# Multiplying a zero tile on TensorE ahead of five early waits

### What is the reference?

```python
# _L0_xattn_ref: cross attention, query = layernorm(x)
attn = jnp.einsum('bsd,bqd->bsq', context, query)
attn = jax.nn.leaky_relu(attn, negative_slope=0.1)
attn = l2norm(attn, axis=2)
a = jax.nn.softmax(jnp.swapaxes(attn, 1, 2) * smooth, axis=2)
weighted_ctx = jnp.einsum('bqs,bsd->bqd', a, context)
cat = jnp.concatenate([query, weighted_ctx], axis=2)
h = jnp.tanh(cat @ W_lin + b_lin)
g = jax.nn.sigmoid(cat @ W_gate + b_gate)
return query * g + h * (1.0 - g)
...
# _L0_ffn_ref: base layer plus the two chosen of 8 low-rank updates
base_out = x_flat @ weight.T + bias
logits = x_flat @ gate_w.T + gate_b
...
xA = jnp.einsum('nd,erd->ner', x_flat, lora_A)
delta_all = jnp.einsum('ner,eor->neo', xA, lora_B)
...
x = x + jnp.tanh(g_xattn[0]) * _L0_xattn_ref(_layernorm(x, axis=-1), ctx_1024, ...)
x = x + jnp.tanh(g_ffn[0]) * _L0_ffn_ref(_layernorm(x, axis=-1), ...)
# then layer 1 (a decayed sum over ctx; 8 experts of 128 x 512 x 128), layers 2 and 3
```

### What does the change do?

TensorE gets 11 matmuls of the zero tile (128x512, float16) ahead of the first transpose, 4 ahead of gates_x, 6 ahead of the first transpose for f0 and 4 more once that norm's variance is there, and 3 ahead of the first low-rank transpose. The zero tile is written by VectorE as its first instruction, and no longer by GpSimd; TensorE begins on it without waiting for GpSimd's constants, for which it then waits before the first transpose.

```diff
-FILLERS = {("turn", ("f2", 0)): [(3, None, 0)], ...
+FILLERS = {("turn", ("a0", 0)): [(11, None, 0)], ("gates_x", 0): [(4, None, 0)], ("turn", ("f0", 0)): [(6, None, 0), (4, "var_ready", norm_no("f0"))], ("lora", 0): [(3, None, 0)],
+            ("turn", ("f2", 0)): [(3, None, 0)], ...
...
             g.memset(ONES[:, :], 1.0)
-            g.memset(ZERO[:, :], 0.0)
...
             part1, stats_at, gate2_at, weight3 = ([None] * TT for _ in range(4))
+            V.memset(ZERO[:, :], 0.0).then_inc(EV["zeros_ready"], 1)
             decay = mark(V.memset(DECAY[:, :], 0.9))
...
-            pe.wait_ge(EV["constants"], 2)
+            pe.wait_ge(EV["zeros_ready"], 1)
             for step, k in ORDER:
                 if (step, k) in FILLERS:
                     fillers(step, k)
+                if (step, k) == ("turn", ("a0", 0)):
+                    pe.wait_ge(EV["constants"], 2)
```

More of the change, by code:

```diff
@@ L323 @@
         FILL_NO[_tile] = _filled[_tile[0]]
-FILLERS = {("turn", ("f2", 0)): [(3, None, 0)], ("turn", ("f2", 1)): [(3, None, 0)], ("turn_h", 0): [(7, "u2_used", TT), (7, "fp4_scaled", 2 * TT)], ("turn", ("a3", 0)): [(4, None, 0)],
+FILLERS = {("turn", ("a0", 0)): [(11, None, 0)], ("gates_x", 0): [(4, None, 0)], ("turn", ("f0", 0)): [(6, None, 0), (4, "var_ready", norm_no("f0"))], ("lora", 0): [(3, None, 0)],
+            ("turn", ("f2", 0)): [(3, None, 0)], ("turn", ("f2", 1)): [(3, None, 0)], ("turn_h", 0): [(7, "u2_used", TT), (7, "fp4_scaled", 2 * TT)], ("turn", ("a3", 0)): [(4, None, 0)],
             ("turn_p3", 0): [(4, None, 0)], ("turn", ("f3", 0)): [(5, None, 0)], ("logits3", 0): [(2, None, 0)], ("turn_f3", (0, 0)): [(2, None, 0)]}
@@ L429, in flamingo_core @@
             "x_loaded", "ctxT_loaded", "ctx_loaded", "vec_loaded", "bias_loaded", "qrows_loaded", "x_stored",
-            "constants", "rows_zeroed", "bias_high", "bias_ready", "ctxT_high", "ctxT_low", "ctx_one_high", "ctx_one_low", "kv_ready",
+            "constants", "zeros_ready", "rows_zeroed", "bias_high", "bias_ready", "ctxT_high", "ctxT_low", "ctx_one_high", "ctx_one_low", "kv_ready",
             "rec_ready", "rec_copied", "gate_tanh", "normed", "ctx_normed", "nT_high", "nT_evacuated", "qT_high", "qT_low", "qT_whole",
```

### Where does the old version spend its time?

One profiled execution on the slowest core, in us unless ns is written; L12 is line 12 of the kernel. 1 busy time (PEld: TensorE's weight loads), 2 busy tenths in 40 slices (PEclk: granted clock), 3 DMA queues, 4 the chain that ended last, 5 costly groups with the idle time before them and its releaser, 6 DMA issues.

```text
span 127.1 us, 2776 instructions; the slowest of 8 cores (125.5 to 127.1 us)
## 1 busy us (share of the span) xinstructions
PE 98.8 (78%) x985; PEld 75.8 (60%) x985; DVE 102.9 (81%) x330; ACT 79.5 (63%) x178; POOL 16.5 (13%) x42
## 2 busy tenths in 40 slices
PE   0062880559699999999997977979888978788992
PEld 0041540427399999999765867969764436354481
DVE  3476779988799999996677889999888995767871
ACT  4238849176579866492389799998373571373550
POOL 6242001102210000000300000000012002204900
PEclk9999999999999999999999999999999999999999
DMA  6799999999300000000000000000000000000001
GB/s 94 142 265 284 307 317 343 332 300 345 156 0 0 0 5 0 0 0 8 0 0 0 5 0 5 0 5 0 0 5 3 0 0 0 3 0 0 5 0 41
DMA packets 3281, 9.44 MB, mean 74 GB/s; under 512 B 500, under 2 KB 1268, under 8 KB 3268
## 3 DMA queue, kind: packets, MB, share of 16 engines
q1 hardware_dynamic: 3268, 9.26, 24.7%
HBM read 9.13 MB, written 0.13 MB: 73 GB/s over the span
## 4 chain that ended last, share of the span: by engine, by line
PE 49%; DVE 30%; issue 7%; ACT 7%; DMA 3%; POOL 1%; SPq 0%; DVEq 0%; ACTq 0%
PE bank L1325 9%; PE bank L1182 6%; PE bank L1196 5%; PE bank L1184 5%; PE bank L1183 5%; DVE experts L1083 3%; DMA ctx_turned<-ctx_turned_dram 3%; DVE experts L1087 3%; PE bank L1335 3%; PE bank L1362 2%; PE bank L1206 2%; PE bank L1475 2%; PE bank L1390 2%; DVE weights_lo L912 2%; PE bank L1346 2%
## 5 line engine op out<-in xcount | busy, mean ns | idle before, releaser
L657 ACT ACTIVATE hidden<-bank,vectors 128x256 f32<-128x256 f32 x32 | 12.3, 483 | 5.9 <-PE bank L1184 5.9
L1196 PE MATMUL bank<-identity,normed 128*128 128x128 f32 x14 | 4.2, 344 | 11.4 <-DVE normed L902 11.0
L1325 PE MATMUL bank<-experts,hidden 128*128 128x128 f32 x96 | 12.4, 279 | 0.0
L1325 PEld LDWEIGHTS bank<-experts,hidden 128*128 128x128 f32 x96 | 11.7, 192 | 0.1
L550 POOL TENSOR_TENSOR tail_rstd<-tail_var_eps,minus_half 128x2 f32<-128x2 f32 x6 | 4.1, 697 | 49.7 <-DVE tail_var_eps L873 49.7
L1196 PEld LDWEIGHTS bank<-identity,normed 128*128 128x128 f32 x14 | 2.1, 152 | 13.7 <-issue 6.8
L1087 DVE TENSOR_TENSOR experts<-experts 128x1024 f16<-128x1024 f32 (+1 forms) x9 | 9.7, 1099 | 0.6 <-ACT experts L688 0.6
L1206 PE MATMUL bank<-zeros 128*128 128x512 f16 x37 | 9.5, 379 | 0.2 <-DVE fp_hidden L804 0.2
L1182 PE MATMUL bank<-qT_hi,experts_in_hi 128*128 128x256 f16 x32 | 8.7, 273 | 0.7 <-DVE qT_lo L761 0.7
L681 ACT ACTIVATE experts<-bank 128x512 f32<-128x512 f32 x16 | 8.7, 601 | 0.3 <-PE bank L1362 0.2
L1183 PE MATMUL bank<-qT_hi,experts_in_lo 128*128 128x256 f16 x32 | 8.7, 273 | 0.0
(11 more groups left out here) (275 smaller groups left out, 315.4 us busy)
## 6 DMA issues: line engine op xcount, KB each, us to landing
experts<-experts_dram SPq DMA_DIRECT2D x8, 512.0 KB, 13.3
weights_stage<-weights_dram SPq DMA_DIRECT2D x3, 512.0 KB, 8.3
weights_stage<-weights_dram SPq DMA_DIRECT2D x1, 832.0 KB, 19.2
weights_stage<-weights_dram SPq DMA_DIRECT2D x1, 640.0 KB, 19.0
fp_weight_rows<-fp_rows_dram SPq DMA_DIRECT2D x1, 576.0 KB, 17.5
weights_stage<-weights_dram SPq DMA_DIRECT2D x1, 424.0 KB, 5.7
weights_stage<-weights_dram SPq DMA_DIRECT2D x1, 196.0 KB, 18.4
bias_rows<-bias_rows_dram SPq DMA_DIRECT2D x1, 131.2 KB
```

Of the source, the lines that this page charges most:

```text
L657: z = a.activation(HF[:, k % NH, i * T:(i + 1) * T], b[:, i * T:(i + 1) * T], ACT.Gelu, bias=VEC[:, m:m + 1], scale=1.0)
L1196: i = nc.tensor.transpose(b[0:rows, n * P:(n + 1) * P], src, IDENT[:, :])
L1325: mm(col(b, j), HF[:, u, h:h + P], w2(k, m), start=m == 0, stop=False)
```

### How fast was the old version?

| what | value |
|---|---|
| time, median of 3 | 128.46 us (128.45 to 128.51) |
| span of the profiled execution, slowest core | 127.1 us (8 cores: 125.5 to 127.1); its own time is not listed |
| busy PE / PEld / DVE / ACT / POOL | 98.8 / 75.8 / 102.9 / 79.5 / 16.5 us |
| PE busy, 0 to 6 us / 6 to 10 / 10 to 16 / 16 to 23 | 0.00 / 2.53 / 3.33 / 2.64 us |
| PE busy, 38 to 70 us | 30.98 us |
| zero-tile matmuls (128x512) | 37, all after 93 us |
| chain that ended last, whole span | PE 49%, DVE 30%, issue 7%, ACT 7%, DMA 3% |

### Did it help?

Change in run time: +0.28%.

The changed kernel takes 128.95 us (median of 20) against 128.68 us for the kernel before (median of 20, measured together with it): a ratio of 1.0028, 95% interval 1.0015 to 1.0041. It is a little slower; 126.9 us was forecast. The profiled execution of after took 128.59 us.

The account below looks back on a forecast made before the run. The first 32 us were taken as bound by a chain of short steps, its matmuls at half pace. Savings of 0.56 (scores), 0.6 (mix) and 0.6 us (small steps) were summed to 1.75 us; forecast 126.9 us, range 126.2 to 128.1.

Parts of the forecast that it names:

- mix products: Twelve mix matmuls on the early chain, 0.104 us apart before, save about half of that each, 0.6 us together.
- small steps: Six steps with transposes, gate, logit and base matmuls on the chain save an estimated 0.1 us each, 0.6 us.
- Six score products: Six 256-column score matmuls early in the chain, starting 0.20 us apart, save 6 x 0.094 = 0.56 us at raised clock.
- the doubt that was stated: Clock may fall in gaps of 0.8 to 1.4 us, mostly between scores and gates; about 0.7 us saving left.
- The expert stage only starts earlier.: Expert stage after the early chain: merely begins sooner, its loads landing well ahead; no size of its own.
- Eleven matmuls cost nothing on the slowest core: Before the first transpose (6.57 us): eleven matmuls take 4.7 us, end near 6 us and cost nothing there.
- The strongest way to a slower end: Clock never rises or falls early; fillers before f0 rows and low-rank turns overrun 0.3 and 0.2 us: 128.9 us; slower: 0.04.

### Why was the prediction wrong?

The change was forecast to save 1.75 us if the raised clock held, 0.7 us if it fell between the scores and the gates, and to end at 126.9 us. It took 128.95 us against 128.68, 0.28% more. (128.46 us less 1.75 is 126.7, so the forecast lay 0.2 us above its own sum; and without the mix products' 0.6 us and half of the small steps' 0.6 us, 0.86 us would have been left, not 0.7.)

**The main cause of the measured outcome** is a second fall of the clock, which the change itself calls up. With zero-tile matmuls ahead of the transposes of the second norm and of the low-rank part, the key products of layer 2, which fill the time until layer 1's expert rows are normed, run at full pace and end early. TensorE then idles for 2.25 us where it idled 0.45 us, and on most cores the granted clock falls to half within 0.6 us of the first expert product, for 3.4 us. There TensorE sets the end: the stage from the first expert product to the first second-layer product takes 5.04 us instead of 3.43. That is 1.6 us lost against 1.1 us saved before it. Told apart by their mean clock, cores with the fall take 126.8 us and cores without it 125.2 us (medians), and the time is that of the slowest of eight: each of 17 executions had at least three cores with the fall. Two runs show that the gap is what opens the way to it. With nine more zero-tile matmuls in the gap no core that stayed clear of another level, 0.81 of the clock, had the fall: 20 core records with a median span of 124.95 us, against 126.05 for the kernel before (that kernel as a whole took 137.54 us, set by the cores at 0.81; the last section has them). With the keys spread over the wait, and no matmul added or taken away, one execution in nine had no such core; it took 127.04 us, the eight others 128.5 to 128.9, and the fall came on 16 of 72 core records instead of at least 95 of 136.

What each step of the forecast came to:

- *Six score products save 0.56 us.* Right: 0.54 us from the score products to the mix products.
- *Twelve mix products save 0.6 us.* Wrong on this core: the clock fell at 13.0 us, after a stretch of little work, and they saved 0.05 us. This was the doubt that was stated; the gaps in the new trace are 0.85, 1.70 and 1.14 us, where 0.8 to 1.4 was foreseen.
- *Small steps save 0.6 us.* 0.05 us came ahead of the scores and 0.48 us between the second norm's transposes and the experts; between the mix products and those transposes came about nothing, as the clock was at half from 13 to 20 us. The sum held, the places did not.
- *"The expert stage only starts earlier."* This is the step that failed. It took the expert stage for a block that moves, with its own clock. Its clock hung on what TensorE did just before, and the change emptied that. The row of the keys stood in the trace of before: 24 products mostly 0.21 us apart, 4.6 us in all, ending 0.45 us ahead of the transposes. At full pace they took 2.8 us. Had I taken that from the 4.6 us too, the gap of over 2 us would have been on the page.
- *Eleven matmuls cost nothing on the slowest core.* They end at 6.07 us, and the first transpose follows with no idle time. Before, cores started it between 5.17 and 6.57 us, 0.14 to 0.15 us behind their first normed rows. After, six of eight start it at 5.86 us with these rows ready at 5.19 to 5.60, so they are held up by 0.1 to 0.5 us, the slowest core by 0.1; on the other two the clock was up by 4.35 and 4.72 us, and nothing is held up. By themselves the eleven brought the kernel from 128.36 to 127.61 us, so this did not make the loss.
- *The strongest way to a slower end* (the zero-tile matmuls ahead of the second norm's transposes and of the low-rank part outlast their waits by 0.3 and 0.2 us) didn't happen: 0.49 and 0.85 us of idle time were left behind them. That its 128.9 us is near the 128.95 measured is chance.

The chances were wrong by the same step: 0.88 for faster rested on a range whose worst case was a clock that isn't raised, and not on one that is raised and then lost at a dearer place.

That the gap is there is not enough for the fall: in the profile cores 3 and 5 had 2.25 us of it as well and kept the clock. What set them apart, as far as that trace shows, is when the clock had first risen: at 6.63 to 6.93 us on the three cores that kept it at the experts, at 4.35 to 6.20 us on the five that lost it. This is one execution, and the order does not hold in every other profile: without the ten matmuls ahead of layer 0's second norm a core whose clock had risen at 6.82 us lost it at the experts too. The Trainium skill (TensorE: Matmul & The Clock Gate, Part 1, "What's actually happening") says that the window in which activity is watched runs freely and doesn't start anew with the kernel. The traces agree as far as they go: the same gap is followed by the fall on some cores of one execution and not on others, and the early rise moves by 2.6 us between cores (4.35 to 6.93) though all began their zero-tile matmuls at 1.19 us.

### What carries over to other kernels?

Matmuls that only keep TensorE's clock up also shorten the real work that used to keep it up. Before placing them, divide all TensorE work behind them by the new pace, look for idle stretches that open, and ask what stands behind each: a fall ahead of a stage that TensorE sets costs more than the same fall in a chain of short steps. With eight cores and the slowest counting, a fall that hit a core seven times in ten was there in all 17 executions, and one that hit a core two times in nine still in eight of nine; what helps must take it from all of them. Here the eleven matmuls alone, with no later ones, were 0.5% faster than the kernel before, and the whole change was not.

### What did the runs show of the hardware that was not expected?

The granted clock had a third level. In the kernel with nine more matmuls ahead of layer 1's normed rows, two cores of the profile stood at 0.81 of the clock from 30.4 and 30.6 us to the end and took some 135 us, and by the mean clock two to eight cores did so in each of six executions. With three more matmuls ahead of those rows it was so in all five executions, without the ten ahead of layer 0's second norm in all six, with the four later waits alone in three of five. The kernel as changed had it in one of 20 (137 us on cores 2 and 3, 138.85 us in all). No execution of the kernel before, of the eleven matmuls alone (four) or of the spread keys (ten) was lengthened so. But the level can come without showing in the time: in the profile of the spread keys two cores went to it at 119.6 and 119.8 us, at the end of spans of 125.5 us. Two executions of the kernel before have a neighbouring pair of cores at a mean clock of 0.991 or 0.992, which is what some 6 us at 0.81 would give (an estimate; no trace of them was kept). In the profiles cores came to the level in neighbouring pairs (0 and 1, 2 and 3, ...), within 0.21 us of each other, while other cores of the same die kept full clock.

The Trainium skill (TensorE: Matmul & The Clock Gate, Part 1, "Seeing it yourself") tells of a peak-current limit that takes a whole die to 13/16 of the clock, 81.2%, once three of its cores run dense matmuls. The level agrees: 0.81 with nine more matmuls, from 31 us on. The extent doesn't: in that profile cores 6 and 7 kept 1.00 while 4 and 5 stood at 0.81; and the kernel before ran dense from 38 to 70 us on all eight cores (30.98 to 30.99 of 32 us busy) at full clock. What calls the level up stays open. It came in kernels with more matmuls than the change and in kernels with fewer, and no run told apart how dense the work near 30 us is and how many cores reach it at full pace together. So whether the second fall can be filled in this kernel without that level was not settled either.
